# Attention on one core: the value projection of two head pairs at once, in a loop body of four pairs

**Profile.** The page is one execution under the profiler, slowest core; times in us unless marked ns, Lnnn a source line. Parts: engine busy times, 40 slices in busy tenths (PEclk is TensorE's granted clock), DMA queues, the critical chain, the costliest instruction groups (busy, mean ns, idle before and its releaser), DMA issues. The chain is left out here.

```text
span 1950.2 us, 34355 instructions
## 1 busy us (share of the span) xinstructions
PE 1663.4 (85%) x11952; PEld 1122.0 (58%) x11952; DVE 1059.8 (54%) x1584; ACT 961.9 (49%) x1537; POOL 1052.4 (54%) x797
## 2 busy tenths in 40 slices
PE   4747994599999999999999999999999985929992
PEld 4536773365565565566566555655655555717771
DVE  5544664755555555555554555565455554616663
ACT  4536873454444444444444544444454444707881
POOL 1672664076556655655665665565566540763663
PEclk9988997599999999999999999999999995969996
DMA  7484772340000010010001001000100100324765
GB/s 225 134 252 152 226 239 78 96 151 28 38 32 27 24 46 24 27 46 24 27 24 46 24 27 46 24 27 24 46 25 26 46 24 22 110 85 165 221 210 138
DMA packets 107826, 158.64 MB, mean 81 GB/s; under 512 B 20453, under 2 KB 83306, under 8 KB 100097
## 3 DMA queue, kind: packets, MB, share of 16 engines
q1 hardware_dynamic: 97792, 141.08, 22.4%
q0 software_dynamic: 9984, 16.96, 2.6%
HBM read 82.59 MB, written 44.38 MB: 65 GB/s over the span
## 5 line engine op out<-in xcount | busy, mean ns | idle before, releaser
L1047 POOL TENSOR_TENSOR pacc<-pacc,Pr 128x768 f32<-128x768 f32 (+3 forms) x320 | 548.4, 1714 | 254.4 <-ACT Pr L1277 239.1
L1277 ACT ACTIVATE Pr<-sc 128x1024 f32<-128x1024 f32 (+3 forms) x386 | 309.0, 810 | 324.9 <-PE sc L1477 324.6
L1073 DVE TENSOR_REDUCE halves<-wide 128x2 f32<-128x1024 f32 (+3 forms) x260 | 266.2, 1024 | 200.9 <-PE wide L1449 137.3
L1490 PE MATMUL zp<-Pr,Vs 128*64 128x512 f32 (+3 forms) x1536 | 290.1, 499 | 0.0
L442 POOL DMA_INDIRECT expert_rows<-yall,ring x184 | 185.3, 1007 | 175.1 <-DVE yall L600 131.8
L571 DVE TENSOR_TENSOR act_l<-act_f,act_h 128x512 fp32r<-128x512 f32 x248 | 171.4, 691 | 156.1 <-ACT act_f L693 156.1
L43 POOL TENSOR_TENSOR pacc<-Pr,ones_g 128x1024 f32<-128x1024 f32 x64 | 121.2, 1893 | 229.8 <-ACT Pr L1277 229.8
L1444 PE MATMUL wide<-KH,QH 64*128 64x512 f32 (+3 forms) x780 | 166.8, 424 | 51.4 <-DVE halves L1073 45.7
L436 POOL DMA_INDIRECT sorted_rows<-rows,slot_i x128 | 131.5, 1027 | 125.1 <-DVE expert_i L559 86.8
L1490 PEld LDWEIGHTS zp<-Pr,Vs 128*64 128x64 f32 x1536 | 93.2, 136 | 142.9 <-issue 127.0
L1444 PEld LDWEIGHTS wide<-KH,QH 64*128 64x128 f32 x780 | 73.4, 185 | 172.7 <-DVE halves L1073 105.3
(11 more groups left out here) (206 smaller groups left out, 3538.3 us busy)
## 6 DMA issues: line engine op xcount, KB each, us to landing
wslot<-split_weights SPq DMA_DIRECT2D x47, 1026.5 KB, 5.4
xbh<-xh_g SPq DMA_DIRECT2D x33, 512.0 KB, 3.0
xbl<-xl_g SPq DMA_DIRECT2D x33, 512.0 KB, 3.6
ring<-sorted_rows SPq DMA_DIRECT2D x46, 260.0 KB, 5.7
split_weights<-wslot SPq DMA_DIRECT2D x9, 1024.0 KB, 7.1
sorted_rows<-ring SPq DMA_DIRECT2D x4, 1495.0 KB, 11.3
sorted_rows<-empty SPq DMA_DIRECT2D x1, 5980.0 KB, 19.4
yall<-in_L_ffn_W SPq DMA_DIRECT2D x16, 256.0 KB, 7.5
```

What stands on the lines that cost most here:

```text
L1047: nc.gpsimd.tensor_tensor(old, old, new, ALU.add).then_inc(padd_ready, 1)
L1073: nc.vector.tensor_reduce(out, wide[:, :, 0:w], AX_X, ALU.max, negate=True).then_inc(wide_free, 1)
L1277: nc.scalar.activation(Pr[s % NPR][:, :, 0:w], sc[s % 2][:, :, 0:w], ACT.Exp, scale=SCALE).then_inc(p_ready, 1)
L1490: last = mm(zp[h, q0 - CH * k:CH], Vs[slot][:, kt, a * C:(a + 1) * C], Pr[s % NPR][:, a, 0:w], start=first, stop=end)
```

**Old kernel.**

- median of 3 runs: 1950.47 us (1949.36 to 1953.11)
- the profiled execution, its own time: 1951.96 us
- its span: 1950.2 us
- TensorE busy: 1663.4 us (85%), 11952 matmuls
- weight loads, beside the matmuls: 1122.0 us (58%)
- VectorE busy: 1059.8 us (54%)
- GpSimd busy: 1052.4 us (54%)
- ScalarE busy: 961.9 us (49%)

**Reference program.**

```python
q = jnp.einsum('bsd,dhk->bshk', resid, W_Q)
k = jnp.einsum('bsd,dhk->bshk', resid, W_K)
v = jnp.einsum('bsd,dhk->bshk', resid, W_V)
scores = jnp.einsum('bqhc,bshc->bhqs', q, k)
scores = scores / jnp.sqrt(jnp.asarray(d_head, dtype=scores.dtype))
causal_mask = jnp.triu(jnp.ones((seq, seq), dtype=bool), k=1)
probs = jax.nn.softmax(jnp.where(causal_mask, MASK_FILL, scores), axis=-1)
z = jnp.einsum('bhqs,bshc->bqhc', probs, v)
out = jnp.einsum('bqhc,chd->bqd', z, W_out) + b_out
```

**Patch.**

`project_V` now multiplies with 256 moving columns, those of two neighbouring pairs. A call handles two row tiles in place of four, so it has 6 matmuls in place of 12 and still fills the 512 columns of `one`. Two calls a unit remain: in an even unit they do the first half of the rows for two pairs, in the following odd unit the second half. `Vs` has twice the columns, and a buffer holds two pairs, so the loop body now has four units (`turn`) and comes back half as often; the other engines' loops are unrolled in the same way. Before the loop there are four calls in place of two, and four copies in place of two.

```diff
-        Vs = [c.sb(f"Vs{s}", [P, ST, P]) for s in range(2)]
+        Vs = [c.sb(f"Vs{s}", [P, ST, 2 * P]) for s in range(2)]
...
-        FIRST_ONE = ("V0", "V1", "nm1")
+        FIRST_ONE = ("V0", "V1", "V2", "V3", "nm1")
...
-                with sp.Fori(0, NP // 2) as ppq:
-                    for j in range(2):
-                        u = b * NP + ppq * 2 + j
+                with sp.Fori(0, NP // 4) as ppq:
+                    for turn in range(4):
+                        j = turn % 2
+                        u = b * NP + ppq * 4 + turn
...
-            def take_values(u, s, i):
+            def take_values(u, s, i, part):
                 act.wait_ge(one_ready, one_count(u, f"V{i}"))
-                nc.scalar.activation(Vs[s][:, i * QT:(i + 1) * QT, :], one[:].rearrange("p (t c) -> p t c", c=P),
+                nc.scalar.activation(Vs[s][:, part * C2:(part + 1) * C2, :], one[:].rearrange("p (t c) -> p t c", c=2 * P),
                                      ACT.Copy).then_inc(one_free, 1)
...
-            take_values(None, 0, 1)
+            take_values(None, 0, 1, 1)
             deviations(2)
             normal_rows(4)
+            take_values(None, 0, 2, 2)
+            take_values(None, 0, 3, 3)
...
-            def project_V(u, pair, i):
+            def project_V(u, pair, i, part):
                 if u is not None:
                     pe.wait_ge(xb_ready, u * 32 + 32)
                 xh, xl = (g.xh, g.xl) if u is None else (xbh, xbl)
                 use(one_count(u, f"V{i}"), one_free)
-                cols = bass.ds(pair * P, P)
-                for t in range(QT):
-                    out, tt = one[:, t * P:(t + 1) * P], slice((i * QT + t) * P, (i * QT + t + 1) * P)
+                cols = bass.ds(pair * P, 2 * P)
+                for t in range(C2):
+                    out, tt = one[:, t * 2 * P:(t + 1) * 2 * P], slice((part * C2 + t) * P, (part * C2 + t + 1) * P)
                     mm(out, xh[:, tt], wvh[:, cols], start=True, stop=False)
                     mm(out, xh[:, tt], wvl[:, cols], start=False, stop=False)
                     last = mm(out, xl[:, tt], wvh[:, cols], start=False, stop=True)
...
-                    last = mm(zp[h, q0 - CH * k:CH], Vs[slot][:, kt, a * C:(a + 1) * C], Pr[s % NPR][:, a, 0:w],
+                    last = mm(zp[h, q0 - CH * k:CH], Vs[turn // 2][:, kt, turn % 2 * P + a * C:turn % 2 * P + (a + 1) * C], Pr[s % NPR][:, a, 0:w],
                               start=first, stop=end)
...
-                        project_V(u, (u + 1) % NP, 0)
+                        project_V(u, (u + 2 - j) % NP, 0, 2 * j)
                         maximum(u, o, 6)
                         scores(u, 8, j, one_count(u, "nm0"))
                         maximum(u, o, 7)
                         scores(u, 9, j, None)
                         maximum(u, o, 8)
-                        project_V(u, (u + 1) % NP, 1)
-                        values(u, 6, j)
-                        values(u, 7, j)
+                        project_V(u, (u + 2 - j) % NP, 1, 2 * j + 1)
+                        values(u, 6, turn)
+                        values(u, 7, turn)
```

More of the change, by code:

```diff
@@ L855, in attention @@
         QT = CH // P
+        C2 = QT // 2
         NPR = 6
@@ L999, in _ @@
                         sp.wait_ge(one_ready, one_count(u, "V1"))
-                        batch_x(bass.ds(batch_of(u + 2) * S, S))
+                        batch_x(bass.ds(batch_of(u + 2 + j) * S, S))
             sp.wait_ge(w_loaded, 32 * (B * NP + 3))
@@ L1029, in _ @@
             with pool.Fori(0, B) as b:
-                with pool.Fori(0, NP // 2) as ppq:
-                    for j in range(2):
-                        u = b * NP + ppq * 2 + j
+                with pool.Fori(0, NP // 4) as ppq:
+                    for turn in range(4):
+                        j = turn % 2
+                        u = b * NP + ppq * 4 + turn
                         for s, (k, kt) in enumerate(steps):
@@ L1189, in _ @@
             with dve.Fori(0, B) as b:
-                with dve.Fori(0, NP // 2) as ppq:
-                    for j in range(2):
-                        u = b * NP + ppq * 2 + j
+                with dve.Fori(0, NP // 4) as ppq:
+                    for turn in range(4):
+                        j = turn % 2
+                        u = b * NP + ppq * 4 + turn
                         low(u, "Q1", 1 - j)
@@ L1312, in _ @@
             normal_rows(2)
-            take_values(None, 0, 0)
+            take_values(None, 0, 0, 0)
             normal_rows(3)
@@ L1334, in _ @@
             with act.Fori(0, B) as b:
-                with act.Fori(0, NP // 2) as ppq:
-                    for j in range(2):
-                        u = b * NP + ppq * 2 + j
+                with act.Fori(0, NP // 4) as ppq:
+                    for turn in range(4):
+                        j = turn % 2
+                        u = b * NP + ppq * 4 + turn
                         exponential(u, 2)
@@ L1350, in _ @@
                         max_rows(u, j, 0)
-                        take_values(u, 1 - j, 0)
+                        take_values(u, 1 - turn // 2, 0, 2 * j)
                         exponential(u, 8)
                         exponential(u, 9)
-                        take_values(u, 1 - j, 1)
+                        take_values(u, 1 - turn // 2, 1, 2 * j + 1)
                         take(u, 1, j)
@@ L1478, in scores, with values @@
                 last.then_inc(sc_ready, 1)
-            def values(u, s, slot):
+            def values(u, s, turn):
                 k, kt = steps[s]
@@ L1531, in _ @@
             pe.wait_ge(set_ready, 1)
-            project_V(None, 0, 0)
+            project_V(None, 0, 0, 0)
             maximum(None, 0, 0)
@@ L1538, in _ @@
             to_columns(3)
-            project_V(None, 0, 1)
-            for i in range(4, NM1):
-                maximum(None, 0, i)
+            project_V(None, 0, 1, 1)
+            maximum(None, 0, 4)
+            maximum(None, 0, 5)
+            project_V(None, 0, 2, 2)
+            maximum(None, 0, 6)
+            project_V(None, 0, 3, 3)
+            maximum(None, 0, 7)
             max_rows(None, 1)
@@ L1560, in _ @@
             with pe.Fori(0, B) as b:
-                with pe.Fori(0, NP // 2) as ppq:
-                    for j in range(2):
-                        u = b * NP + ppq * 2 + j
+                with pe.Fori(0, NP // 4) as ppq:
+                    for turn in range(4):
+                        j = turn % 2
+                        u = b * NP + ppq * 4 + turn
                         o = 1 - j
@@ L1568, in _ @@
                         project_Q(u, o, u + 1)
-                        pe.wait_ge(one_free, u * len(ONE) + one_count(None, "V1"))
-                        values(u, 0, j)
-                        values(u, 1, j)
+                        pe.wait_ge(one_free, u * len(ONE) + one_count(None, "V3"))
+                        values(u, 0, turn)
+                        values(u, 1, turn)
                         sums(u, 0)
@@ L1580, in _ @@
                         maximum(u, o, 2)
-                        values(u, 2, j)
-                        values(u, 3, j)
+                        values(u, 2, turn)
+                        values(u, 3, turn)
                         maximum(u, o, 3)
@@ L1589, in _ @@
                         max_rows(u, 0)
-                        values(u, 4, j)
-                        values(u, 5, j)
-                        project_V(u, (u + 1) % NP, 0)
+                        values(u, 4, turn)
+                        values(u, 5, turn)
+                        project_V(u, (u + 2 - j) % NP, 0, 2 * j)
                         maximum(u, o, 6)
@@ L1608, in _ @@
                         max_rows(u, 1)
-                        values(u, 8, j)
-                        values(u, 9, j)
+                        values(u, 8, turn)
+                        values(u, 9, turn)
                         sums(u, 1)
@@ L1616, in _ @@
                         project_K(u, j, u + 2)
-                        values(u, 10, j)
-                        values(u, 11, j)
+                        values(u, 10, turn)
+                        values(u, 11, turn)
             end = B * NP
```

**Effect.** Change in run time: -1.1%.

The changed kernel took 1931.43 us (median of four runs, 1927.16 to 1933.41) against 1951.79 us for the kernel before, measured beside it: a ratio of 0.9893, with a 95% interval of 0.9881 to 0.9905. About 20 us were gained, half of what was forecast.

A forecast was written before the change was run, and what follows sets the result against it. TensorE was taken as the bound, so matmuls leaving its stream should save their time: 1950.5 - 43 for the halved projection matmuls + 1.5 for the longer start, about 1909 us, range 1903 to 1925 us.

The forecast's parts named there:

- What bounds the stretch: Stretch around the value projections: TensorE bounds it, busy 71.4 of 75 us; other engines have 30 us or more to spare.
- The price of a wide matmul: Value projection: 256 columns cost about 0.11 to 0.12 us; 12 fewer matmuls save 1.34 us a unit, 43 us overall.
- The rival forecast: Value projection: 256 columns take 0.22 us each, nothing is saved, about 1955 us; slower was given 0.04.
- the longer start: Before the loop: extra projections and two copies cost perhaps 1 to 2 us, entered in the sum as 1.5.
- No new wait behind the projections: Maximum after a projection call: moves up 0.67 us, yet no new wait for VectorE to empty its bank.
- The loop's return: Branch back of the attention loop: half the returns may give a little; no size given.

**Why the prediction was half right.**

**What bounds the stretch: right.** The prediction said that TensorE sets the pace, since it was busy for 71.4 of 75 us while the other engines had time to spare. What left TensorE's stream did leave the time: a unit (one pair of heads of one batch, 32 in all) went from 37.76 to 36.57 us wherever the loop did not branch back.

**The price of a wide matmul: right, a little too low.** The prediction took a matmul of 256 columns to cost 0.11 to 0.12 us, like one of 128, reading this from the scores' matmuls at 256 columns and from other projections at 512; its sum used 0.11. On the whole array they start 0.12 us apart. The first matmul of a call takes 0.22 us to the next one's start, where it took 0.16, so a call of the projection saves 0.58 us (1.49 to 0.91) and not 0.67; over two calls and 32 units this is 37 us in place of 43. With the wide matmuls alone, in a body of two units, the kernel took 1914.5 us, against 1951.7 us before (it covers only half of the rows, with as many matmuls as the changed kernel). The rival forecast, 0.22 us for a wide matmul and 1955 us in all, is refuted by these distances. The 1 to 2 us that the sum gave to the longer start can't be read from the runs: the first output comes at 427.9 us, and between 426.8 and 429.7 us in three kernels that keep the start as it was.

**No new wait behind the projections: right.** The prediction expected the row maxima, which follow the projections, to wait no longer for VectorE. These waits of TensorE were 44.2 us before and 43.3 us after.

**The loop's return: wrong, and this is the step that failed.** The prediction took the longer body for harmless ("half the loop returns may give a little"), and its sum has no term for it. The branch back to the start of the body was free before, units with it being no longer than the others (37.7 and 37.8 us), and was made expensive: at each of the 7 returns of the four-unit loop TensorE stands still for 1.4 to 2.2 us, and the profile shows nothing that it waits for, 12.2 us in all. After three of these gaps the granted clock falls to 0.50, the 1.2 GHz level, which costs about 1.6 us each on top, so that the returns cost 17.2 us together. That is the gap between the 37 us that the matmuls gave and the 20 us that were measured. Of the 22 us by which the forecast missed, about 17 are this term and about 6 the price of the wide matmuls, which alone would have left the time within its range.

**The main cause: TensorE's unrolled loop body no longer stays loaded.** With TensorE's loop alone unrolled to four units, and nothing else changed, the kernel before became slower by 16.7 us (1968.35 us against 1951.68), with seven such gaps; with the other engines' loops alone unrolled, it took 1951.19 us. The instruction queue shows the reason: 24 packets of instructions in the whole kernel before, 113 in the changed one and 113 with TensorE's loop alone unrolled, 24 with the others'. From return to return 12 packets of about 16 KB come in. The standstill ends with them: at all 29 returns with a gap, in three kernels, TensorE starts 1.60 to 1.86 us after a packet has ended, whether the gap was 1.25 or 2.27 us long. That it is the length and not the number of units, a body of two shows that was made longer by more mask matmuls: with about 2330 instructions of TensorE in the body and some 180 KB fetched per turn all its 15 returns have gaps (22.5 us), and with about 1570 instructions, by estimate at most 120 KB, none has.

The Trainium skill has the mechanism, in "Runtime: NRT & Kernel Launch", section "Instruction fetch mechanics": engines hold instructions in a small memory that is refilled in blocks of 16 KiB, it gives 128 KiB for TensorE, and a taken branch to a target that isn't in it must fetch that block first, with a stall. The traces agree with the blocks (1.46 MB in 89 packets) and with the stall at the branch, and they don't contradict the 128 KiB: by the estimates from the bytes fetched, the limit lies between about 120 and 180 KB. The same section of the Trainium skill says that only two blocks are held; for TensorE the traces differ, since a body of about 98 KB (half of what the four-unit body fetches, an estimate) comes back with a distance of 1.23 us and without traffic, and the measurement decides.

**What stays open.** The exact length at which the gaps begin was not measured. Nor is it shown why three of the gaps were followed by the lower clock and the others not: 1.88, 2.20 and 1.89 us were, one of 1.91 us wasn't. Nor is it known what TensorE does in the 1.6 to 1.9 us between the end of a packet and its first matmul. A kernel that does the full wide projection with a body of two units was not built; it would have to choose the buffer of values at run time, and what that costs is unknown.

**What to carry to other kernels.**

Before unrolling a loop further, count the instructions of the engine that has the most of them: a body that comes back for free can cost 1.3 to 2.3 us of standstill at each return once it is longer than what stays loaded (here between about 1570 and 2330 instructions of TensorE), and more where the clock falls after it. The signs are an idle time ended by "issue" at the first instruction of the body and more packets on the instruction queue; look for both whenever a change alters the length of a loop, and take the price off the gain. For fp32r matmuls of few columns, read the distance between starts, not the recorded duration: here 128 columns cost 0.11 us and 256 cost 0.12, so widening the moving operand took a call of the projection from 1.49 to 0.91 us.

**What the runs showed of the hardware that was not expected.**

- A return of the loop costs TensorE nothing with bodies of about 1310 and 1570 instructions, and 1.25 to 2.3 us of idle time with about 2330 and more, in all of 29 returns seen in three kernels. The first matmul comes 1.60 to 1.86 us after a packet of instructions has ended.
- The loops of four units on the other engines, of at most about 260 instructions in the trace, showed no such cost (ratio 0.9996, 0.9987 to 1.0006).
- After three of the changed kernel's gaps, of 1.88 to 2.20 us, the granted clock was 0.50 for about 3 us; before the first of them it had been 1.00, with TensorE busy for 69.9 of 75 us (471 to 546 us). Each cost about 1.6 us beyond the gap.
